# Causal mask matmuls of an attention chunk, split into 32 x 32 tiles of the TensorE array

**Profile.** How to read it: one execution, slowest core, us unless ns; L and a number is a source line. 1 busy time by engine, 2 the same in 40 slices (tenths; PEclk the granted TensorE clock), 3 DMA queues, 4 the chain that set the end, 5 groups by cost and what they waited for, 6 DMA issues and landing times. The chain is left out here.

```text
span 618.2 us, 16604 instructions
## 1 busy us (share of the span) xinstructions
PE 505.3 (82%) x4582; PEld 380.6 (62%) x4583; DVE 423.7 (69%) x1147; ACT 313.0 (51%) x667; POOL 302.6 (49%) x511
## 2 busy tenths in 40 slices
PE   0577598999999999999788785979999999999910
PEld 0344366666666666666554443569999999999910
DVE  3245377888888888888642426668888887878815
ACT  1103256666666666666555423426666666666610
POOL 3415033766676676776454352443444444434435
PEclk9999699999999999999977986989999999999965
DMA  8117411122221222222200018711122122122147
GB/s 230 47 43 247 161 45 61 66 69 71 77 74 66 79 70 70 73 67 69 68 29 27 9 40 348 218 34 39 51 58 59 51 55 55 49 63 54 37 145 263
DMA packets 43221, 53.15 MB, mean 86 GB/s; under 512 B 7489, under 2 KB 35206, under 8 KB 42800
## 3 DMA queue, kind: packets, MB, share of 16 engines
q1 hardware_dynamic: 32992, 36.24, 18.4%
q0 software_dynamic: 4960, 13.82, 6.8%
q10 hardware_dynamic: 5232, 2.63, 1.5%
HBM read 26.04 MB, written 12.14 MB: 62 GB/s over the span
## 5 line engine op out<-in xcount | busy, mean ns | idle before, releaser
L612 ACT ACTIVATE prob<-st 128x768 f32<-128x768 f32 x128 | 103.7, 810 | 111.8 <-PE st L1132 108.4
L784 DVE TENSOR_REDUCE m<-mx 128x6 f32<-128x768 f32 x128 | 122.3, 955 | 51.3 <-PE mx L1128 46.3
L573 POOL DMA_INDIRECT ydram<-yo,xr x75 | 74.0, 987 | 107.4 <-ACT yo L733 104.5
L1121 PE MATMUL st<-qk 26*128 26x256 f32 (+1 forms) x512 | 58.2, 303 | 32.0 <-ACT prob L612 15.0
L1121 PEld LDWEIGHTS st<-qk 26*128 26x128 f32 x512 | 40.4, 189 | 63.8 <-DVE m L784 25.5
L1125 PE MATMUL mx<-qk 24*128 24x128 f32 (+1 forms) x512 | 66.6, 339 | 9.8 <-DMA qk<-hl 5.0
L477 POOL DMA_INDIRECT routed<-pay,pos_i x64 | 65.2, 1018 | 18.8 <-issue 18.8
L722 ACT ACTIVATE gl<-fgl 128x384 f32<-128x384 f32 x75 | 39.4, 525 | 51.2 <-DVE fgl L1043 51.2
L1361 PE MATMUL pv<-we,actT 128*128 x450 | 62.4, 275 | 1.2 <-ACT actT L726 1.2
L1361 PEld LDWEIGHTS pv<-we,actT 128*128 128x128 f32 x450 | 60.6, 191 | 1.7 <-issue 1.7
L1150 PE MATMUL pv<-prob,vaug 128*18 128x256 f32 (+1 forms) x1024 | 56.7, 341 | 0.0
(11 more groups left out here) (161 smaller groups left out, 1187.7 us busy)
## 6 DMA issues: line engine op xcount, KB each, us to landing
qk<-hl SPq DMA_DIRECT2D x192, 64.0 KB
xr<-routed SPq DMA_DIRECT2D x77, 65.0 KB, 1.8
we<-in_we POOLq DMA_DIRECT2D x1, 4608.0 KB, 17.6
be_row<-in_be SPq DMA_DIRECT2D x1, 4608.0 KB, 19.9
be_row<-ydram SPq DMA_DIRECT2D x16, 256.0 KB, 7.5
we<-in_we SPq DMA_DIRECT2D x1, 2304.0 KB, 8.4
x2T_all<-x2T SPq DMA_DIRECT2D x16, 128.0 KB, 2.1
out<-be_row ACTq DMA_DIRECT2D x8, 256.0 KB, 3.9
```

The source lines that it names most:

```text
L573: gp.indirect_dma_start(out=ydram, out_offset=bass.IndirectOffsetOnAxis(ap=xr[:, k, D:D + 1].bitcast(U32), axis=0), in_=yo[:, k, :], in_of ...
L612: sc.activation(prob[:, c % 4], st[:, :, 0:PCOLS], ACT.Exp).then_inc(sem("exp"), 1)
L784: ve.tensor_reduce(m3[:, c // 4, first:first + 2, :], mx[:, :, 0:3 * P].rearrange("p b (k c) -> p b k c", k=3), AX.X, ALU.max, negate=True ...
L1121: mm(st[:, jj, cols], qk[rows, p, g, 1, keys], qk[rows, p, g, 0, kb * P:S], start=(kb == 0), stop=False)
```

**Timings so far.**

- time, median of 3 runs (lowest, highest): 628.49 us (624.08, 628.74)
- profiled execution: time, span: 620.36 us, 618.2 us
- mean granted TensorE clock: 0.941
- busy over the span: PE, DVE, ACT, POOL: 505.3, 423.7, 313.0, 302.6 us
- busy in 150 to 210 us: PE, DVE, ACT, POOL: 55.51, 50.48, 37.79, 41.62 us of 60
- masks on `mx` (L1128), 256 of them: 52.3 us busy, 288 ns mean
- masks on `st` (L1132), 256 of them: 50.3 us busy, 279 ns mean
- maxima (L784), 128 of them: 122.3 us busy, 955 ns mean
- exponentials (L612), 128 of them: 103.7 us busy, 810 ns mean
- a value tile of 256 columns (L1150) at 183.6 us: 391 to 393 ns

**Task.**

```python
scores = jnp.einsum('bhqd,bhkd->bhqk', q, k) / jnp.sqrt(jnp.float32(D_K))
causal = jnp.tril(jnp.ones((S, S), dtype=bool))
scores = jnp.where(causal, scores, -jnp.inf)
attn = _my_softmax(scores, axis=-1)
ctx = jnp.einsum('bhqk,bhkd->bhqd', attn, v)
```

**Change tried.** Each mask matmul (128 rows, 128 output rows) becomes four: for each of the four groups of 32 output rows, a matmul with 32 rows of contraction, on the row group that the head's own scores use. So that the 32 mask rows that belong to output group b lie on any row group, the mask constant is laid out anew, four blocks side by side and repeated for the four row groups (128 x 1024 values in place of 128 x 256). Its cast to bf16 moves from VectorE to ScalarE.

```diff
-        mask_b = asb("mask_b", [P, 2, 2, P], BF16)
+        mask_b = asb("mask_b", [P, 2 * HG, 2, P], BF16)
...
-        mask_raw, tri_raw = raw[:, 0:2 * P], raw[:, 2 * P:3 * P]
+        mask_raw, tri_raw = raw[:, 0:2 * HG * P], raw[:, 2 * HG * P:(2 * HG + 1) * P]
...
             sc.activation(warm[:], ident[:, 0:1], ACT.Exp)
+            sc.copy(mask_b[:], mask_raw.rearrange("p (a c) -> p a c", c=P).unsqueeze(2).to_broadcast([P, 2 * HG, 2, P])).then_inc(sem("masks_cast"), 1)
...
-            ve.tensor_copy(mask_b[:], mask_raw.rearrange("p (a c) -> p a c", a=2).unsqueeze(2).to_broadcast([P, 2, 2, P]))
...
             pe.wait_ge(sem("cast_done"), 1)
+            pe.wait_ge(sem("masks_cast"), 1)
...
+                def masks(banks, pair, kind):
+
+                    for jj in range(2):
+                        j = 2 * pair + jj
+                        rows = slice(j * HROWS, (j + 1) * HROWS)
+                        for b in range(HG):
+                            i = mm(corners(banks[b * HROWS:(b + 1) * HROWS, jj, :]), ident_b[rows, rows], mask_b[rows, kind * HG + b], start=False, stop=True)
+                    return i
...
                     if top:
-                        for jj in range(2):
-                            i = mm(corners(mx[:, jj, :]), ident_b[:], mask_b[:, 1], start=False, stop=True)
-                        i.then_inc(sem("max"), 1)
+                        masks(mx, 1 - pair, 1).then_inc(sem("max"), 1)
                     if core:
-                        for jj in range(2):
-                            i = mm(corners(st[:, jj, :]), ident_b[:], mask_b[:, 0], start=False, stop=True)
-                        i.then_inc(sem("st"), 1)
+                        masks(st, pair, 0).then_inc(sem("st"), 1)
...
+def by_rows(m):
+
+    return np.tile(m.reshape(HG, HROWS, P).transpose(1, 0, 2).reshape(HROWS, HG * P), (HG, 1))
...
-        "ident": np.eye(P, dtype=f), "rope": rope, "mask": np.concatenate([later, later.T], 1),
+        "ident": np.eye(P, dtype=f), "rope": rope, "mask": np.concatenate([by_rows(later), by_rows(later.T)], 1),
```

**Estimate beforehand.** Attention chunks were taken as bound by the maxima loop, or by TensorE's filler work or the exponential. From 628.5 us, 15 off for 128 chunks at 0.12 and 3 on at the start gave 616 us, range 602 to 630.

**Effect.** The edit cost 3.5% of the run time.

The change made the kernel slower: 648.57 us median (645.26 to 658.79, 5 runs) against 625.33 us before (622.68 to 628.74, 5 runs). The ratio is 1.035, 95% interval 1.029 to 1.042, about 22 us. The profiled execution took 645.26 us, with a span of 643.1 us against 618.2. Some executions were disturbed, longer and at a lower granted clock (one of the five after, and some of the experiments'): the ratios leave them out, where half or more were disturbed the others' times are given, and the trace of the kernel with 64-column pieces is of one.

The account below looks back on a forecast made before the run.

Parts of the forecast that it names:

- a tile starts every 5 to 7 ns: Attention masks on TensorE: sixteen starts take about 0.10 us, plus one 0.11 stream, so 0.21 instead of 0.45 per chunk.
- predicted 0.06: Maxima loop of a chunk: the last mx mask starts at about 0.05 instead of 0.11 us, only 0.06 earlier.
- predicted 0.24: Exponential's side of a chunk: the last st mask starts about 0.10 instead of 0.34 us after the first mask, 0.24 earlier.
- The rival that I named, 27 ns for each: Mask matmuls: each of sixteen needs its own load and 27 ns or more of issue; about 638 us; slower had 0.16.
- the side it stood for: The whole kernel becoming slower, given a chance of 0.16, against 0.63 for faster by over 1%.
- Its price of 638 us: Whole kernel, if small matmuls cost 27 ns or more each: maxima come 0.07 us later in each chunk.
- a chunk of the loop gains 0.12 us on average, 15 us in all: Attention's 128 chunks: 0.06 us gained where the maxima loop binds, up to 0.24 elsewhere; mean 0.12, 15 us off.
- the two loops over VectorE and ScalarE: Attention chunks: TensorE's scores wait for VectorE's maxima (0.96) and ScalarE's exponentials (0.81); both loops about 2.0 to 2.2 us.
- the longer constant and its cast cost about 3 us at the start: Kernel start: fourfold mask constant, ScalarE cast of 2048 columns about 2.2 us, with the load 3 us added.
- the sum as a whole: Whole kernel: 628.5 less 15 us from the chunks plus 3 us at the start gives 616 us.

**Why the prediction was wrong.**

The prediction was 616 us, 12 us faster; the kernel became 22 us slower.

**The main cause, as measured, has two parts of about equal size.** The mask tiles add 576 instructions to TensorE's loop body (1,284 before, 1,860 after), and at each of the loop's two jumps back the body had to be brought in again: TensorE stood still 4.7 and 4.2 us with nothing to wait for, and 45 instruction packets came instead of 19. The same holes and the same 45 packets came when the whole masks were cut into as many matmuls of 64 columns, with no small tile. With the tiles kept, but the masks whole in one of the loop's three steps, the holes went, 26 packets were left, the loop fell from 167.6 to 154.8 us, its time before, and the ratio to the kernel before from 1.035 to 1.018. The other part is TensorE's clock in the steps outside the loop: 30 of 127 chunks ran at 1.2 GHz instead of 7 (five of them in the loop, behind its holes). With the masks whole there as well, the kernel fell from 633.46 to 621.24 us, with six slow chunks, which is the time of the kernel before (621.54 on the same chip); with tiles only there it took 630.6 against 623.21, and 16 more slow chunks, at 0.67 us each, make up 10.7 of the 11.2 us by which its last chunk starts later. Why the tiles bring the slow clock stays open.

**That a tile starts every 5 to 7 ns, so that sixteen take 0.21 us in place of 0.45: right in the main.** They start every 3 to 4 ns, and the next matmul follows 0.26 us after the first tile, so 0.19 us are saved and not 0.24. The reduction starts 0.05 us earlier (predicted 0.06), the exponential 0.18 (predicted 0.24). The rival that I named, 27 ns for each, did not happen, though the side it stood for did. Its price of 638 us also left out the 3 us of the start: 128 times 0.07 and 3 make 640.

**That a chunk of the loop gains 0.12 us on average, 15 us in all: the size was wrong.** In the five quiet loop steps a step of eight chunks took 16.83 us on average instead of 17.21, 0.37 us less, or 0.047 per chunk. The direction was right for most: in one and the same step of both traces the eight chunks changed by -0.14, -0.18, -0.19, +0.19, -0.25, -0.17, +0.69 and -0.29 us (my differences of start times). The +0.69 is a wait that was hidden before, for the transfers that bring the rows of q and k. Timeline of the kernel after, PE:

```profile
194.97 0.39 PE L1131 MATMUL st<-qk 26*128 26x256 f32 x2 [0.81 <-DMA qk<-hl]
```

TensorE came earlier and found its rows not there yet. I had looked at the two loops over VectorE and ScalarE and left out the third, over the transfer queue. TensorE's waits for these rows, over the whole loop, in the kernel before and then after (us in total, times, longest):

```profile
PE st L1121 <- DMA qk<-hl: 0.4, 1, 0.4
```

```profile
PE st L1131 <- DMA qk<-hl: 4.9, 6, 2.0
```

**That the longer constant and its cast cost about 3 us at the start: right in kind, 2.0 in size.** The first scores start at 32.19 us against 30.17. The cast took 1.88 us where I had put 2.2 (timeline of the kernel after):

```profile
12.09 1.88 ACT L597 CAST mask_b<-prob 128x2048 bf16<-128x2048 f32 x1
```

**What failed was the sum as a whole: it priced the sixteen instructions by the array's time alone.** Nothing in it asked how many instructions the loop body holds, and it took TensorE's clock as given, though what it took away was array work. These two it put at nothing, and they measured 12.8 us in the loop (the small gain there taken off) and 7 to 12 us outside of it. By the measured quiet steps alone the gain would have been about 0.047 x 128 = 6 us, less the 2 us of the start.

The Trainium skill, "Runtime: NRT & Kernel Launch", section "Instruction fetch mechanics", says that TensorE's instruction memory holds 128 KiB, 2,048 instructions, filled in blocks of 16 KiB (256 instructions), and that a taken branch to a target outside the current window of two such blocks forces a fetch before execution goes on. The packets agree in size (45 of them, 0.74 MB, are 16 KB each) and the holes at the jumps agree in kind. The window of two blocks does not agree: a body of 1,284 instructions, over five blocks, jumped back with no packet from 165 to 240 us. Nor is the 2,048 confirmed: a body of 1,860 was brought in again, and one of 1,668 stayed at one position and not at another. An estimate from the page's 256 per block fits the counts: the tiles make the program 1,920 instructions longer (576 in the loop, 1,344 outside), 7 or 8 packets, which leaves some 18 of the 26 added ones, nine for each jump back; with one step of the loop whole it is 1,728 longer, 7 packets, and 26 came in place of 19.

**What to carry to other kernels.**

Before splitting an instruction in a hardware loop into many, count the loop body of that engine and look at the instruction queue's packets before and after: a body that just stayed in the memory costs microseconds at every jump back once it doesn't (4.7 and 4.2 here). Small tiles do run side by side, but work taken off TensorE is worth only what the next wait leaves of it (here 0.05 of 0.19 us per chunk), and in stretches where the matmuls already stand far apart it may cost the clock, as in the first and last steps here. Read the granted clock, and the length of one recurring matmul, in each stage before crediting a saving there.

**What the runs showed of the hardware that I had not expected.**

- Where a loop body lies matters, not only its length. A body of 1,668 instructions ran across both jumps back, from 165 to 240 us, without one instruction packet; with 224 instructions more ahead of the loop the same body was brought in again, with 13 packets in that stretch and holes of 2.9 and 1.8 us close together. By the same estimate of 256 per block, a body of this length touches seven blocks or eight, according to where it begins, which would explain it; no run tests that.
- Work for nothing is no sure way to hold the clock: four more matmuls of 128 columns per chunk ahead of all masks went with 16 slow chunks instead of 26, and the same four between two groups of small tiles with 29 instead of 23.
- The fast clock also came later with tiles outside the loop. The first clock record of a trace is the rise to 2.4 GHz: at 54.1 us before and 56.5 with tiles in the loop alone, but at 84.6 to 89.8 us in the three kernels with tiles outside of it and no useless work, 75.8 with useless work ahead of the masks and 117.7 with it between them.
- The granted clock of a stretch reads 1.00 where the trace has no record of it yet. In 75 to 93 us after the change it reads 1.00, while the scores' matmul lasts 0.58 us as it does at the slow clock, until the first record at 89.4 us (timeline, PE, below). So the mean granted clock is too high for such a kernel. The Trainium skill, "TensorE: Matmul & The Clock Gate", section "Seeing it yourself", warns that the clock events of a trace are not always reliable; here, from the first record on, they agree with the lengths of the scores' matmuls.

```profile
85.69 0.58 PE L1131 MATMUL st<-qk 26*128 26x256 f32 x2
...
89.25 0.44 PE L1131 MATMUL st<-qk 26*128 26x256 f32 x2
...
91.21 0.38 PE L1131 MATMUL st<-qk 26*128 26x256 f32 x2 [0.29 <-DVE m L784]
```
